# Bias widened by TensorE, masks summed further ahead, and a closing group of four column tiles in a fused two-layer kernel

## The diff under test

The bias row is loaded once into one partition at the start, multiplied by a row of ones on TensorE into 128 partitions, copied to bf16 in ring slots by ScalarE, and moved to its place in `mo` by one VectorE copy. The loads of the first two chunks of tile 1 wait for the last half of x in place of an earlier one. From the end of tile 5 on, mask sums run two chunks ahead of their use. `LAST` has four column tiles (12 to 15) in place of three; the weights of tile 15 of the second layer go to the staging buffer, not to the ring. `fm` is laid out row block by row block, so that a closed row block's part can hold `xmid`; `xmid` halves go to six buffers (two in the staging buffer, four in `fm`), their loads move from the queue of SyncE to that of GpSimd, and the last two halves of y are finished and stored in two parts each. The second-layer statistics form the constant of a row by one operation less in the chain after the reciprocal.

```diff
-LAST = [(13, 0), (14, 0), (13, 1), (14, 1), (15, 0), (15, 1)] + [(j, i) for i in range(2, 8) for j in (13, 14, 15)]
+LAST = [(12, 0), (13, 0), (15, 0), (12, 1), (13, 1), (14, 0), (15, 1), (14, 1), (12, 2), (13, 2), (15, 2), (14, 2)] + \
+    [(j, i) for i in range(3, 8) for j in (12, 13, 14, 15)]
+XBUF = [0, 1, 2, 0, 3, 1, 4, 0, 5, 1, 2, 3, 4, 0, 5, 1]
+PARTS = [1] * 14 + [2, 2]
+XUSE = [XBUF[:n].count(XBUF[n]) for n in range(16)]
...
-FFN = FIRST + [(j, i) for j in range(3, 13) for i in range(TC)] + LAST
+FFN = FIRST + [(j, i) for j in range(3, 12) for i in range(TC)] + LAST
...
-        fm_v = fm[:, :].rearrange("p (kc t) -> p kc t", t=1024)
+        stageb = stage[:, :].bitcast(BF16)
+        fmf = fm[:, :].bitcast(F32)
...
-        slot = lambda q: wr[:, (q % RING) * CW:(q % RING + 1) * CW]
+        brow = wr[:, 4 * CW:6 * CW]
+        bwide = wr[:, 6 * CW:8 * CW]
+        slot = lambda q: (wr[:, (q % RING) * CW:(q % RING + 1) * CW] if q < 2 * NCH - 4 else
+                          stageb[:, (q % 4) * CW:(q % 4 + 1) * CW])
...
+        xfin = lambda n: (stage[:, 4096 + XBUF[n] * HALF:4096 + (XBUF[n] + 1) * HALF] if XBUF[n] < 2 else
+                          fmf[:, (XBUF[n] - 2) * HALF:(XBUF[n] - 1) * HALF])
...
+        bslot = lambda j: 3 if j == JN - 1 else j % 3
...
-            def load_xmid(i):
-                for h in range(2):
-                    s = (i % 2) * 2 + h
-                    e.wait_ge(d_xm[s], 16 * (i // 2 + 1))
-                    if i < 2:
-                        e.wait_ge(v_n3, 2 * (i + 6) + h + 1)
-                        e.wait_ge(a_sq3, 2 * (i + 6) + h + 1)
-                        e.wait_ge(d_xm[s], 16 * 4)
-                    else:
-                        e.wait_ge(d_y[s], 16 * (i // 2))
-                    e.dma_start(out=xhalf(i, h),
-                                in_=d_xmid[i * 128:(i + 1) * 128, h * HALF:(h + 1) * HALF]).then_inc(d_xf[s], 16)
-
-            load_xmid(0)
-            load_xmid(1)
-            for i in range(TC):
-                for h in range(2):
-                    e.wait_ge(v_y, 2 * i + h + 1)
-                    e.dma_start(out=o_y[i * 128:(i + 1) * 128, h * HALF:(h + 1) * HALF],
-                                in_=xhalf(i, h)).then_inc(d_y[(i % 2) * 2 + h], 16)
-                if i + 2 < TC:
-                    load_xmid(i + 2)
+            for n in range(16):
+                i, h = n // 2, n % 2
+                for p in range(PARTS[n]):
+                    e.wait_ge(v_y, sum(PARTS[:n]) + p + 1)
+                    e.dma_start(out=part(o_y[i * 128:(i + 1) * 128, h * HALF:(h + 1) * HALF], n, p),
+                                in_=part(xfin(n), n, p)).then_inc(d_y[XBUF[n]], 16)
+            for b in range(6):
+                e.wait_ge(d_y[b], 16 * sum(PARTS[n] for n in range(16) if XBUF[n] == b))
...
+                if t == 2 * JN - 1:
+                    if c == 0:
+                        e.wait_ge(d_xm[0], 16 * 4)
+                        e.wait_ge(d_xm[1], 16 * 4)
+                        e.wait_ge(v_n3, 14)
+                        e.wait_ge(a_sq3, 14)
+                    e.dma_start(out=slot(q), in_=src[q % NCH, :, :]).then_inc(d_wl, 16)
+                    return
...
+            def load_xmid(n):
+                i, h = n // 2, n % 2
+                b = XBUF[n]
+                if XUSE[n] > 0:
+                    e.wait_ge(d_y[b], 16 * XUSE[n])
+                elif b < 2:
+                    e.wait_ge(v_n3, 16)
+                    e.wait_ge(a_sq3, 16)
+                    e.wait_ge(d_xm[2 + b], 16 * 4)
+                else:
+                    e.wait_ge(t_mm, ROW_END[b - 2] + 1)
+                    e.wait_ge(t_z, b - 1)
+                e.wait_ge(d_xm[(i % 2) * 2 + h], 16 * (i // 2 + 1))
+                e.dma_start(out=xfin(n), in_=d_xmid[i * 128:(i + 1) * 128, h * HALF:(h + 1) * HALF]
+                            ).then_inc(d_xf[b], 16)
...
+                if 3 <= j < JN - 1:
...
+                b = bslot(j)
...
+            e.dma_start(out=brow[0:1, :], in_=i_bias[0:1, :]).then_inc(d_bias, 16)
...
-            e.wait_ge(d_x[5], 32)
+            e.wait_ge(t_bias, 8)
+            e.wait_ge(d_x[7], 32)
             for c in range(2):
                 load_w(1, c)
-            e.wait_ge(v_a1, TC)
-            e.wait_ge(a_n1, TC)
-            e.dma_start(out=mo[:, 7 * 4096:8 * 4096],
-                        in_=i_bias[0:1, :].broadcast_to([128, D])).then_inc(d_bias, 16)
+            e.wait_ge(v_bias, 1)
             for c in range(2, 4):
                 load_w(1, c)
...
-            for t in range(3, 2 * JN):
+            for t in list(range(3, 2 * JN - 3)) + [2 * JN - 1, 2 * JN - 3, 2 * JN - 2]:
+                if t == 2 * JN - 3:
+                    load_xmid(0)
+                    load_xmid(1)
                 for c in range(4):
                     load_w(t, c)
                 if t - JN >= 3:
                     load_bb(t - JN)
+            for n in range(2, 16):
+                load_xmid(n)
...
-                    ins = e.matmul(bank[:, 0:NS], fm[:, k * 1024 + i * 128:k * 1024 + (i + 1) * 128],
+                    ins = e.matmul(bank[:, 0:NS], fm[:, i * 4096 + k * 128:i * 4096 + (k + 1) * 128],
...
-                        e.wait_ge(d_w[(4 * t + c) % RING], w_cnt(4 * t + c))
+                        if j == JN - 1:
+                            e.wait_ge(d_wl, 16 * 4)
+                        else:
+                            e.wait_ge(d_w[(4 * t + c) % RING], w_cnt(4 * t + c))
...
+            e.wait_ge(v_k, 5)
+            e.wait_ge(d_bias, 16)
+            for b in range(8):
+                if b >= 4:
+                    e.wait_ge(a_bias, b - 3)
+                e.matmul(pm[b % 4][:, :], onesb[0:1, :], brow[0:1, b * 512:(b + 1) * 512],
+                         start=True, stop=True).then_inc(t_bias, 1)
...
+                if c == 0:
+                    e.wait_ge(a_bias, 8)
                 head_chunk(0, c, -1, -1)
...
                     attn_block(j, i)
-                    if j < HEAD and i in (5, 6):
-                        mask_groups(4 * (j + 1) + i - 5)
-                    if j == HEAD - 1 and i == 7:
-                        mask_groups(4 * HEAD + 2)
-                        mask_groups(4 * HEAD + 3)
-                    if j >= HEAD and i % 2 == 0 and j + 1 < JN:
-                        mask_groups(4 * (j + 1) + i // 2)
+                    if j < HEAD - 1 and i in (5, 6):
+                        mask_groups(q + i - 5)
+                    if j == HEAD - 1:
+                        mask_groups(q + i - 4)
+                    if j == HEAD and i < 2:
+                        mask_groups(q + i)
+                    elif j >= HEAD and i % 2 == 0 and q + 1 + i // 2 < NCH:
+                        mask_groups(q + 1 + i // 2)
...
+                e.tensor_scalar(s4(C, i), s4(SUM, i), -1.0 / D, None, ALU.mult).then_inc(v_s4, 1)
                 e.wait_ge(a_sd4, i + 1)
                 e.reciprocal(s4(R, i), s4(SD, i)).then_inc(v_s4, 1)
-                e.wait_ge(v_s4, b + 4)
-                e.scalar_tensor_tensor(s4(C, i), in0=s4(SUM, i), scalar=-1.0 / D, in1=s4(R, i),
-                                       op0=ALU.mult, op1=ALU.mult).then_inc(v_s4, 1)
                 e.wait_ge(v_s4, b + 5)
                 e.wait_ge(v_s2, 17)
-                e.tensor_add(s4(C + 1, i), s4(C, i), s2(C, i, 1)).then_inc(v_s4, 1)
+                e.scalar_tensor_tensor(s4(C + 1, i), in0=s4(C, i), scalar=s4(R, i), in1=s2(C, i, 1),
+                                       op0=ALU.mult, op1=ALU.add).then_inc(v_s4, 1)
...
+                    n = 2 * i + h
+                    for p in range(PARTS[n]):
+                        e.wait_ge(a_xc, sum(PARTS[:n]) + p + 1)
+                        x = part(xfin(n), n, p)
+                        e.scalar_tensor_tensor(out=x, in0=part(mohalf(i, h), n, p), scalar=s4(R, i),
+                                               in1=x, op0=ALU.mult, op1=ALU.add).then_inc(v_y, 1)
...
-            for j in range(HEAD):
+            e.wait_ge(a_n1, TC)
+            e.tensor_copy(out=mo[:, 7 * 4096:8 * 4096], in_=bwide).then_inc(v_bias, 1)
+            e.wait_ge(v_bias, 1)
+            for j in range(HEAD - 1):
...
-            mask_apply(q + 3)
+            mask_sum(q - 2)
+            mask_apply(q - 2)
+            mask_sum(q - 1)
+            mask_apply(q - 1)
+            for i in range(4):
+                evict(HEAD - 1, i)
+            mask_sum(q)
+            for i in range(4):
+                evict(HEAD - 1, 4 + i)
+                if i < 3:
+                    mask_sum(q + i + 1)
+                mask_apply(q + i)
             mask_sum(q + 4)
             for j in range(HEAD, JN - 1):
+                q = 4 * (j + 1)
                 for i in range(TC):
                     evict(j, i)
-                    q = 4 * (j + 1) + (i + 1) // 2
                     if i % 2 == 0:
-                        mask_apply(q)
-                    elif q < NCH:
-                        mask_sum(q)
```

(117 more changed lines are left out.)

## The computation

```python
# attn: bm[n, k] is 1 where the 32x32 block of mask has any nonzero element
out = jnp.einsum('bsk,nk->bsn', data, weight * bm) + bias
# ffn: one LoRA expert for each row, by the largest gate logit
top1 = argmax(x @ gate_w.T + expert_bias)
ffn  = x @ W_up.T + lora_B[top1] @ (lora_A[top1] @ x)
# the whole
x = x + layernorm(attn(layernorm(x)))
x = x + layernorm(ffn(layernorm(x)))
```

## The kernel as it stood

| | before |
|---|---|
| time, median of 3 runs | 1106.09 us |
| profiled execution, its own time | 1107.7 us |
| its span on the slowest core | 1106.2 us |
| TensorE matmul busy | 983.1 us (89%) |
| VectorE busy | 460.1 us (42%) |
| ScalarE busy | 318.3 us (29%) |
| TensorE idle before the transposes, waiting for VectorE's normalized x | 40.5 us |
| TensorE idle waiting for W_up chunks | 13.8 us |
| TensorE idle waiting for mask sums | 12.3 us |

### Profiler output for the unedited kernel

The page is one execution under the profiler, slowest core; times in us unless marked ns, Lnnn a source line. Parts: engine busy times, 40 slices in busy tenths (PEclk is TensorE's granted clock), DMA queues, the critical chain, the costliest instruction groups (busy, mean ns, idle before and its releaser), DMA issues.

```text
span 1106.2 us, 22766 instructions; the slowest of 8 cores (1093.8 to 1106.2 us)
## 1 busy us (share of the span) xinstructions
PE 983.1 (89%) x9160; PEld 868.9 (79%) x9160; DVE 460.1 (42%) x773; ACT 318.3 (29%) x918; POOL 78.6 (7%) x150
## 2 busy tenths in 40 slices
PE   1365999998999999999985999899999999999980
PEld 1354888886888888888874888788888888888870
DVE  6773666666666666666654650000000000004443
ACT  3643111111111111111364772122222222225443
POOL 0002000000000000000010002000000000000000
PEclk9577999999999999999996999899999999999986
DMA  8999999999999999999999985944444444334998
GB/s 272 291 284 243 217 239 222 221 226 222 259 223 216 229 221 228 218 228 222 231 270 284 301 287 122 174 83 78 78 78 78 78 78 77 68 72 145 296 317 324
DMA packets 40903, 221.25 MB, mean 200 GB/s; under 512 B 5216, under 2 KB 5728, under 8 KB 22240
## 3 DMA queue, kind: packets, MB, share of 16 engines
q0 software_dynamic: 19488, 68.72, 38.4%
q1 hardware_dynamic: 18720, 134.29, 37.1%
q10 hardware_dynamic: 2592, 16.78, 3.8%
HBM read 254.94 MB, written 33.55 MB: 261 GB/s over the span
## 4 chain that ended last, share of the span: by engine, by line
PE 75%; DMA 18%; DVE 2%; ACT 2%; issue 2%; SPq 0%; POOL 0%; DVEq 0%; ACTq 0%; POOLq 0%
PE pm L290 72%; DMA y<-stage 6%; DMA wr<-bu 5%; DMA mo<-x 5%; PE pt L276 2%; DMA mo<-bias 1%; PE pm L349 1%; DVE stage L558 1%; DMA stage<-xmid 1%; ACT fm L674 1%; ACT stage L717 1%; DVE wr L424 0%; PE pk L327 0%; DVE bnst L410 0%; DVE psj L433 0%
## 5 line engine op out<-in xcount | busy, mean ns | idle before, releaser
L290 PE MATMUL pm<-wr,fm 128*128 128x256 bf16 x8192 | 930.4, 275 | 28.1 <-DMA wr<-bu 13.8
L290 PEld LDWEIGHTS pm<-wr,fm 128*128 128x128 bf16 x8192 | 802.0, 99 | 130.6 <-issue 31.1
L682 ACT ACTIVATE junk<-mo 128x256 bf16<-128x256 bf16 x128 | 53.4, 417 | 374.2 <-DVE mo L453 373.7
L433 DVE TENSOR_REDUCE psj<-stage 128x64 bf16<-128x2048 int32 x64 | 145.7, 2278 | 0.3
L540 DVE TENSOR_REDUCE st<-acc 128x2 f32<-128x32 f32 x8 | 1.4, 180 | 326.8 <-ACT junk L709 326.8
L703 ACT ACTIVATE mo<-pm 128x256 bf16<-128x256 f32 x128 | 48.9, 382 | 274.9 <-PE pm L349 274.9
L453 DVE SCALAR_TENSOR_TENSOR mo<-pm,mo 128x256 bf16<-128x256 f32 x128 | 54.0, 424 | 151.3 <-PE pm L290 136.8
L447 DVE TENSOR_TENSOR wr<-wr,bm 128x1024 int32<-128x1024 int32 x64 | 78.4, 1225 | 6.7
L235 POOL DMA_DIRECT2D wr<-bu x64 | 35.3, 568 | 470.7 <-PE pm L349 363.2
L276 PE MATMUL pt<-identb,wr 128*128 128x128 bf16 x256 | 29.8, 304 | 43.6 <-DVE wr L424 40.5
L235 POOL DMA_DIRECT2D wr<-bw x64 | 34.1, 548 | 418.9 <-PE pm L290 317.7
(11 more groups left out here) (57 smaller groups left out, 250.8 us busy)
## 6 DMA issues: line engine op xcount, KB each, us to landing
stage<-mw SPq DMA_DIRECT2D x64, 1024.0 KB, 13.2
wr<-bw POOLq DMA_DIRECT2D x64, 512.0 KB, 19.6
wr<-bu POOLq DMA_DIRECT2D x64, 512.0 KB, 10.4
mo<-x SPq DMA_DIRECT2D x16, 1024.0 KB, 26.9
stage<-x SPq DMA_DIRECT2D x16, 1024.0 KB, 11.3
xmid<-stage ACTq DMA_DIRECT2D x16, 1024.0 KB, 11.8
stage<-xmid SPq DMA_DIRECT2D x16, 1024.0 KB, 7.2
y<-stage SPq DMA_DIRECT2D x16, 1024.0 KB, 10.0
```

Source lines behind the costliest of these rows:

```text
L290: ins = e.matmul(bank[:, 0:NS], fm[:, k * 1024 + i * 128:k * 1024 + (i + 1) * 128], slot(4 * t + c)[:, u * NS:(u + 1) * NS], start=(k == 0 ...
L433: e.tensor_reduce(out=psj[:, (q % 4) * 64:(q % 4 + 1) * 64], in_=mslot(q).rearrange("p (g w) -> p g w", w=32), axis=AX.X, op=ALU.add).then ...
L682: e.activation(junk[:, :], moblk(j, i), AF.Square, accum_out=accq(j, i)).then_inc(a_q, 1)
```

## A guess before measuring

It took the kernel as bound by the bias's arrival at the start, VectorE's mask sums at tile 6 and transfers at the end: 8 + 2 + 6 + 3 + 12 = 31 us, less 3, so 1106 - 28 = 1078 us, range 1063 to 1094.

## Measured

New time over old: 0.9681, so faster.

The changed kernel takes 1071.22 us (median of 4 runs, 1067.71 to 1071.66) against 1106.07 us before; the ratio is 0.9681 with a 95% interval of 0.9655 to 0.9707, so it is faster by 35 us. Times are medians of all executions, while the ratios leave out those in which the cores of one die ran at a lower clock and the whole took some per cent longer. The profiled execution is the quickest of the four, 1067.71 us, and its slowest core is core 4; before it was core 7.

What follows compares the result with a forecast made beforehand.

Steps and rivals of the forecast that it cites:

- a shorter stretch after the last matmul: End of the kernel: four closing column tiles start stores earlier, leaving some 15 us of tail in place of 27, gaining 12 us.
- TensorE's stalls there: End, between 1040 and 1076 us: 3 of the 4.75 us that TensorE stood still would go.
- The wait for the bias: Start of the first layer: one on-chip copy removes about 8 of the 8.8 us TensorE stands idle.
- the earlier x: Start: holding tile 1's weights back lets the last x chunks land a little earlier, worth 2 us.
- The mask sums: Tile 6, a stretch of 15 us: sums taken two chunks ahead return some 6 of 7 us.
- The 3 us taken off for weights that come late in the middle: Middle, where transfers are dense: weights that now come late cost 3 us, deducted from the gains.
- The quarter stores: End: two quarter stores shorten the last step; no size of their own was given.
- The other side named: Early gains become weight waits in the middle, reloads behind stores delay TensorE: about 1095 us, within 2% (that outcome 0.29).

## Review

### Why the prediction was right

It forecast 1078 us with a range of 1063 to 1094 us and faster by over 2% as the likeliest case; the kernel took 1071.2 us, a ratio of 0.968. The direction and the mechanisms at the two main places were right. Three terms were put too small, one too large, and one deduction was not called for; the range of 31 us was wide enough for all of it. The gains named below as read from the traces add up to 40.0 us, since the two profiled executions lie that far apart, and the medians 35 us.

The main cause is that the first row block now closes 26 blocks and not 19 before the last matmul, so that the stores of y and reloads of xmid run beside matmuls, not behind them: the first close comes 94 us ahead of the last matmul's end in place of 75 us, and in the last row block ScalarE no longer waits for xmid. With the closing group set back to three column tiles, all else as changed, the kernel lost 19.5 of the 35 us (1088.6 us, 0.9857 of before against 0.9681, with 5.7 us of doubt on either side); the DMA engines were then busy throughout the end, TensorE stood still for 10.2 us waiting for evictions, and 20.9 us remained after the last matmul in place of 12.8 us. The second cause is the bias: with its DMA put back the kernel lost 13.9 us (0.9807, 5.4 us of doubt). These two and the mask sums (3.1 us with the old order back, not separated from zero) add up to 36.5 us, against 35.3 us for the whole change. What the six buffers and the shorter chain of the statistics are worth was not measured by itself.

Point by point:

- The end. The prediction gave 12 us for a shorter stretch after the last matmul and 3 us for TensorE's stalls there, 15 us. The traces show 14.2 and 6.4 us. The stretch after the last matmul was put at 15 us and measured at 12.8 us: transfers, forecast at 99 us against 94 us of matmuls, no longer hold it up at all, and what is left is the work of the last close. The stalls were mis-sized most: 3.6 us of standing went, not 3 us, and what came behind the longer stall was left out. Before, the 32 matmuls behind a stall of 3.45 us took 6.27 us in place of 3.66 us, at a granted clock of 0.52; a stall of 1.30 us had no slower matmuls behind it.
- The start. The wait for the bias, a hole of 8.8 us in TensorE, was put at 8 us and the earlier x at 2 us. The first blocks came 13.6 us earlier: the hole, x 2.6 us earlier, and, left out, the lower clock behind the hole. There 64 matmuls took 9.28 us, and 32 at full clock take 3.49 us, so 2.3 us more. The Trainium skill, "TensorE: Matmul & The Clock Gate", section "What's actually happening", says that the clock falls from 2.4 to 1.2 GHz when the array has been idle and comes back when it is busy; the trace agrees, with 0.51 granted, the lower of the two levels, in the 4.5 us behind the hole and 1.00 in the 4.8 us behind those.
- The credit of 2 us to holding back the weights of tile 1 is shown at the start, not in the time. With that gate undone alone, the last x chunk and the first eviction came 3.9 and 4.4 us later as means of the eight cores, on every core; the time rose by 1.3 us, with 3.6 us of doubt on either side. With the gate kept and the bias on a DMA again, the first eviction came 2.5 us earlier than before the change: the DMA started 5.0 us earlier but took 2.5 us longer. So the on-chip bias lets more of the gate's gain through.
- The mask sums. Summing the masks two chunks ahead was to return 6 of 7 us; the traces give 4.3 us and the run with the old order 3.1 us, with 6.9 us of doubt on either side. What the forecast had wrong is that VectorE would keep up: with a sum and a mask application between evictions it needs 4.0 us for a block of 3.5 us, so TensorE waits in short pieces.
- The 3 us taken off for weights that come late in the middle: no loss is seen there. From the first layer's masks to the 91st block of the second layer the trace gained 1.5 us more, and the wait for W_up chunks was 12.5 us in place of 13.8 us.
- The quarter stores, counted as part of the shorter last step, are worth 1.7 us after the last matmul as means of the eight cores (14.6 us with the last stores in halves, 12.9 us with quarters); timed runs can't show so little (0.9684 against 0.9681).
- The other side named, reloads that stand behind stores in one queue and early gains lost in the middle, did not come about. With the reloads moved back to the queue of the stores the time stayed the same within 4.9 us (1069.8 us, 0.9687), though ScalarE waited for them again in the last row block and the stretch after the last matmul grew from 12.9 to 15.2 us (means). With the DMA of the bias put back, the first eviction came 11.7 us later and the time rose by 13.9 us, so the start's gain arrived at the end, within the 5.4 us of doubt.

### What to carry to other kernels

When results can leave only after a last tile, count how much transfer each closing brings and let the first close come that much ahead of the last matmul; here one more column tile side by side was worth 19.5 us, while the queue of the reloads made no difference that the time shows. A hole in TensorE can cost more than its length: holes of 8.8 and 3.45 us had 2.3 and 2.6 us of slower matmuls behind them here, one of 1.30 us had none. A constant that many evictions wait for should be prepared while the engines wait for the first data, so that only a short copy stands at its place.

### What the runs showed of the hardware that was not expected

- The same broadcast DMA of the bias, started 5.0 us earlier, landed only 2.5 us earlier (means of the eight cores): it took 15.3 to 16.9 us in place of 12.2 to 15.2 us. The slowest core alone would say 0.6 us.
- The transfer-heavy middle of the kernel varies by itself: from the last eviction of the first layer to the ninth of the second the whole change took 60.5 us (543.37 to 603.91 us) and the kernel with y in halves, where that stretch is the same code, 63.9 us (543.67 to 607.55 us). The eight cores of the whole change's one execution take 57.7 to 63.5 us there. Differences of 3 us between two single traces there say nothing.
- At the end the DMA engines moved 317 GB/s beside matmuls, and 349 GB/s in the run with three closing tiles, with a share of 1.00; before, with almost no matmuls, it was 320 GB/s.
